# Unnormalized exponentials in the first cross-attention, the division moved onto the weighed rows

## What was changed

In the first cross-attention GpSimd no longer multiplies the exponentials by the inverse sums. TensorE turns the exponentials as they are, one step earlier. After the weighing VectorE multiplies the rows in `row_p` by the inverse sums into `y2`, and adds the residual in a second pass. The second cross-attention is as before.

```diff
@@ stage_attend
-    TT2 = TS + 2
+    TT2 = TS + 2 if enter else TS + 1
@@ gpsimd
-                    if live(s - TI):
+                    if enter and live(s - TI):
                         normalize(s - TI)
@@ vector
                 def invert(m):
                     dve.wait_ge(exp_done, m + 1)
                     dve.tensor_reduce(total[:, m % 2, :], e[:, m % ER], AX_X, ALU.add).then_inc(sum_done, 1)
-                    wait(dve, probs_done, m - 1)
+                    if enter:
+                        wait(dve, probs_done, m - 1)
                     dve.wait_ge(sum_done, m + 1)
                     dve.reciprocal(inverse[:, m % 2, :], total[:, m % 2, :]).then_inc(inverse_done, 1)
@@ vector, leave_rows, without enter
+                        dve.wait_ge(inverse_done, m + 1)
+                        dve.tensor_tensor(y2[:, m % 2, :].rearrange("p (h d) -> p h d", h=H),
+                                          row_p[:, :].rearrange("p (h d) -> p h d", h=H),
+                                          inverse[:, m % 2, :].unsqueeze(2).to_broadcast([P, H, DH]),
+                                          ALU.mult).then_inc(divided, 1)
+                        dve.wait_ge(divided, m + 1)
                         dve.wait_ge(res_loaded[m % 2], (m // 2 + 1) * 16)
-                        dve.tensor_tensor(y2[:, m % 2, :], row_p[:, :], res[:, m % 2, :], ALU.add).then_inc(y2_done, 1)
+                        dve.tensor_tensor(y2[:, m % 2, :], y2[:, m % 2, :], res[:, m % 2, :], ALU.add).then_inc(y2_done, 1)
@@ tensor
                 def turn(m, half):
-                    if half == 0:
+                    if half == 0 and enter:
                         pe.wait_ge(probs_done, m + 1)
+                    if half == 0 and not enter:
+                        pe.wait_ge(exp_done, m + 1)
```

More of the change, by code:

```diff
@@ L1248, in stage_attend @@
         else:
+            divided = st.sem("divided")
             gained = st.sem("gained")
```

## What the kernel has to compute

```python
Q = q @ Wq.T + bq
K = k @ Wk.T + bk
V = k @ Wv.T + bv
scores = jnp.einsum('bhqd,bhkd->bhqk', Q_, K_) / D_HEAD ** 0.5
if use_causal_mask:
    scores = jnp.where(causal, scores, jnp.float32(-1000000000.0))
sim = jax.nn.softmax(scores, axis=-1)
att = jnp.einsum('bhqk,bhkd->bhqd', sim, V_)
att_h = att.transpose(0, 2, 1, 3).reshape(Bq, Sq, D_MODEL)
att_h = att_h + q
att_h = _layer_norm(att_h, ln_g, ln_b)
```

## Where the time went without the edit

| what | value |
|---|---|
| time before, median of 3 | 3806.07 us (3802.38 to 3813.17) |
| the profiled execution's own time | 3806.41 us |
| its span | 3804.7 us |
| PE busy in the stretch 150 to 200 us | 47.70 of 50 us |
| DVE busy there | 39.11 us |
| ACT busy there | 35.60 us |
| POOL busy there | 36.81 us |
| granted TensorE clock there | 1.00 of full speed |

### One profiled run, no edit

How to read it: one execution, slowest core, us unless ns; L and a number is a source line. 1 busy time by engine, 2 the same in 40 slices (tenths; PEclk the granted TensorE clock), 3 DMA queues, 4 the chain that set the end, 5 groups by cost and what they waited for, 6 DMA issues and landing times. The chain is left out here.

```text
span 3804.7 us, 56387 instructions
## 1 busy us (share of the span) xinstructions
PE 3582.7 (94%) x21224; PEld 2630.3 (69%) x21224; DVE 1890.0 (50%) x3919; ACT 1448.2 (38%) x2688; POOL 1225.8 (32%) x929
## 2 busy tenths in 40 slices
PE   7996999999969988999999999978999879999999
PEld 6885888888858864445444545537888758888887
DVE  5775333333322238667666666626777633323232
ACT  4775211111122213555555555553555531111111
POOL 3775500000001102455453454545555333000000
PEclk9998999999989998999999999998999989999999
DMA  3333311111115554133223213122222132000000
GB/s 100 115 109 117 108 45 45 45 45 45 45 72 203 187 179 98 46 82 87 53 64 96 70 47 88 29 80 63 70 78 76 45 114 81 34 33 33 33 33 23
DMA packets 227363, 286.67 MB, mean 75 GB/s; under 512 B 26390, under 2 KB 110102, under 8 KB 227120
## 3 DMA queue, kind: packets, MB, share of 16 engines
q1 hardware_dynamic: 220880, 273.42, 23.6%
q10 hardware_dynamic: 6240, 9.96, 1.0%
HBM read 173.49 MB, written 109.31 MB: 74 GB/s over the span
## 5 line engine op out<-in xcount | busy, mean ns | idle before, releaser
L972 ACT ACTIVATE sa_pt<-sa_sc 128x512 f32<-128x512 f32 (+3 forms) x1280 | 607.5, 537 | 485.8 <-PE sa_sc L1036 480.3
L384 ACT ACTIVATE ff_act_out<-ff_up,cols 128x512 f32<-128x512 f32 x256 | 176.5, 690 | 1183.9 <-PE ff_up L79 1183.9
L401 DVE CAST ff_h_hi<-ff_act_out 128x512 fp32r<-128x512 f32 x256 | 143.9, 562 | 920.1 <-ACT ff_act_out L384 920.1
L932 DVE TENSOR_REDUCE sa_part_max<-sa_mp 128x1 f32<-128x512 f32 x768 | 482.5, 683 | 155.6 <-PE sa_mp L1024 154.9
L1024 PE MATMUL sa_mp<-sa_ks,sa_qs 96*128 96x512 f32 (+3 forms) x1280 | 476.3, 391 | 28.9 <-DMA sa_qs<-qk 14.9
L1036 PE MATMUL sa_sc<-sa_qs,sa_ks 97*128 97x512 f32 (+3 forms) x1280 | 491.0, 402 | 7.3 <-ACT sa_pt L972 5.6
L1036 PEld LDWEIGHTS sa_sc<-sa_qs,sa_ks 97*128 97x128 f32 x1280 | 238.8, 190 | 296.3 <-ACT sa_pt L972 152.5
L77 PE MATMUL ff_up<-ff_x_hi,ff_w_hi 128*128 128x512 f32 x1024 | 406.7, 397 | 31.2 <-DVE ff_x_lo L227 19.9
L79 PE MATMUL ff_up<-ff_x_hi,ff_w_lo 128*128 128x512 f32 x1024 | 404.6, 395 | 0.0
L78 PE MATMUL ff_up<-ff_x_lo,ff_w_hi 128*128 128x512 f32 x1024 | 404.1, 395 | 0.0
L77 PE MATMUL ff_acc<-ff_w_hi,ff_h_hi 128*128 128x512 f32 x1024 | 401.7, 392 | 0.0
(11 more groups left out here) (174 smaller groups left out, 6412.0 us busy)
## 6 DMA issues: line engine op xcount, KB each, us to landing
sa_ks<-qk SPq DMA_DIRECT2D x90, 256.0 KB, 4.2
sa_qs<-qk SPq DMA_DIRECT2D x90, 256.0 KB, 4.6
norm_t<-at_zt SPq DMA_DIRECT2D x64, 256.0 KB, 2.8
ff_x_raw<-norm_t SPq DMA_DIRECT2D x64, 256.0 KB, 5.9
ff_y<-y_a SPq DMA_DIRECT2D x16, 1024.0 KB, 5.8
qk<-qkv_hi SPq DMA_DIRECT2D x16, 1024.0 KB, 4.2
qk<-qkv_lo SPq DMA_DIRECT2D x16, 1024.0 KB, 6.5
at_x_raw<-in_x_t SPq DMA_DIRECT2D x32, 256.0 KB, 3.6
```

The costliest lines, as they stand in the source:

```text
L384: act.activation(act_out[:, j % 2, :], up[:, j % 2, :], ACT.Gelu, bias=b1[:, j:j + 1]).then_inc(gelu_done, 1)
L401: dve.tensor_copy(h_hi[:, j % 4, :], act_out[:, j % 2, :]).then_inc(hi_done, 1)
L932: dve.tensor_reduce(found, mp[:, i % MP, 0:width], AX_X, ALU.max).then_inc(item_read, 1)
L972: act.activation(pt[:, g % PT, h, start:CH], sc[:, (g * HG + h) % SC, start:CH], ACT.Exp, scale=SCALE).then_inc(exp_done, 1)
```

## Forecast, written ahead of the run

TensorE was taken to pace the first cross-attention's steady steps, latency its drain. From 3806 us, 10 us for the steps and 6 us for the drain gave 3790, stated as 3791 us, 8 times in 10 between 3782 and 3801.

## On the chip

The kernel needs nearly the same time, 0.42% less.

The changed kernel takes 3791.94 us, the median of five runs (3787.55 to 3793.11), against 3806.07 us before (the median of five runs as well). The ratio is 0.9958 with a 95% interval of 0.9944 to 0.9973: faster by 0.4%. Its profiled execution took 3791.19 us with a span of 3789.5 us.

What follows compares the result with a forecast made beforehand.

Steps and rivals of the forecast that it cites:

- What set the pace: Steady first cross-attention: TensorE paces 9.26 us steps, losing 0.3 to 0.4 us before the second score group, 8.2 us over 20 steps.
- The size of a step's gain: Steady first cross-attention: TensorE saves about 0.4 us on some 25 steps, 9 to 10 us.
- The inverse deviation: GpSimd's small result in the first cross-attention, awaited by VectorE for 1.03 us: arrives about 1 us earlier.
- VectorE's added pass: First cross-attention: one more 512-column pass of about 0.7 us, landing before L1626, so q_lo is not late.
- The 0.80 us of idle: VectorE's idle for ScalarE before L1626 in a steady step, taken as room for the added pass of about 0.7 us.
- the strongest way to slower: First cross-attention: VectorE's added passes outgrow its idle by some 0.6 us in 32 steps, giving 3819 us; slower: chance 0.06.
- The drain: End of the first cross-attention: one latency-bound drain step of 7.6 us goes, about 6 us net.
- its return in the fill: Filling steps of the first cross-attention: the turning moved there gives some 1 to 2 us back.
- The sum: Whole kernel: 3806 - 10 - 6 = 3790 us, stated as 3791 us.
- The later stages: Stages after the first cross-attention: taken as unchanged.

## Looking back

### Why the prediction was right

The prediction was 3791 us; 3791.94 us was measured, 14.1 us below the kernel before. The main cause is that GpSimd's 2.25 us multiply no longer stands ahead of a small result, the layer norm's inverse deviation, for which VectorE, and behind it TensorE, waited: a step of the first cross-attention takes 8.78 us in place of 9.25 us, 10.74 us over 23 steps. Most of what this stage gained besides comes from one drain step fewer. The steps of the prediction, one by one.

**What set the pace: right.** It said that TensorE paces the steady part of the first cross-attention, and that it loses time before the second score group since VectorE empties the score banks late, VectorE being late for GpSimd's inverse deviation, and GpSimd for its 2.25 us multiply. With the multiply merely left out of the old kernel, together with the waits for it, a step took 8.78 us in place of 9.25 us, as in the changed kernel; with a multiply of that size put back into the changed kernel it took 9.71 us, TensorE's scores waited 0.68 us a step, and the kernel was slower than before (3815.63 us against 3807.72 us in the same session). In that last kernel TensorE does not wait for the multiply itself, so the cost comes by GpSimd's queue and not by TensorE's turning having waited for its result. It is slower than the kernel before because GpSimd's first addition for the output there collides with VectorE's new addition and takes 1.73 us in place of 1.28 us. With the turning put back by one step alone, the step stayed 8.78 us, so the move has no part in it.

**The size of a step's gain: right, a little small.** It took 0.4 us on 25 steps, 10 us. The gain is 0.47 us on 23 steps, 10.74 us. The missing part is seen at the matmul behind the gap. Before, the first score matmul started 0.53 us after the last projection matmul (158.61 and 159.14 us) and the second 0.23 us later (159.37 us); now these distances are 0.12 and 0.14 us. That is 0.41 us ahead of the first score matmul and 0.09 us more to the next one. These two rows of the kernel before stand on either side of that first score matmul:

```profile
158.61 0.28 PE L79 MATMUL at_q_p<-at_zq_hi,at_wq_lo 128*128 128x256 f32 x1
...
159.37 0.30 PE L78 MATMUL at_sc<-at_k_lo,at_q_hi 128*128 128x308 f32 x1
```

The inverse deviation was to come about 1 us earlier. Against TensorE's last projection matmul it came 0.84 us earlier (1.47 us ahead of it before, 2.31 us now), and against the end of the reciprocal only 0.42 us: GpSimd lost its 2.25 us multiply, but it now waits 1.58 us for VectorE's variance, which the longer passes delay.

**VectorE's added pass: right that it is free in a step, mis-sized.** The added pass was put at 0.7 us, from the old one. The two passes take 0.68 and 1.20 us against the old 0.68 us, so 1.20 us were added. The multiply from PSUM costs what it was said to; the addition of two SBUF tiles takes 0.69 us alone and 1.20 us in most steps, because GpSimd's addition for the output runs at that time, and it ends 0.55 us after GpSimd's in every step where they overlap. With the addition reading PSUM it took 0.69 us under the same GpSimd operation. The Trainium skill, "SBUF — State Buffer", section "Who interferes with whom", says that a VectorE instruction with two SBUF inputs contends with a GpSimd instruction that reads SBUF. The traces agree in both directions (VectorE's 0.69 us became 1.20 us, and GpSimd's 1.28 us became 1.73 us where VectorE came first).

The mis-sized term did no harm because VectorE had more room than the 0.80 us that was counted. The 0.80 us of idle before VectorE makes q_lo, the low part of the queries, are used up, but the inverse deviation, for which it had waited 1.03 us, now comes with 0.17 us of waiting, and the subtraction still ends 0.57 us before TensorE needs the banks. So the strongest way to slower, VectorE setting the pace because its added work outgrows the 0.80 us, had its first half right (1.2 us were added) and not its second. That VectorE does not set the pace is shown by the kernel whose addition reads PSUM: VectorE's work in a step was 0.5 us shorter there, and the step stayed 8.77 us. A third pass of 0.68 us left the step at 8.77 us too, but it only filled time in which the addition had waited for GpSimd, so by how much VectorE could still grow is known from the 0.57 us alone.

**The drain: right, its return in the fill uncertain.** It said that one drain step of 7.6 us goes and that 1 to 2 us come back in the fill, 6 us net. With the turning alone put back by one step, the drain was 49.21 us in place of 42.62 us, 6.6 us longer, and the fill and the steps 0.8 us shorter (the last tile's q_lo started at 301.12 us against 301.95 us): 5.8 us net at the next stage's first load. The time was 3798.1 us. Step 9 started 1.17 us earlier with the turning put back, which is the size that was said; but between the changed kernel and the two variants that turn at the same place (addition from PSUM, third pass) it moved by 0.32 and 3.05 us too, so one trace each does not settle the return in the fill.

**The sum.** From the runs, in the first stage: 13.1 us from relieving GpSimd (361.93 to 348.84 us with the multiply left out), 1.5 us lost outside the steady steps with VectorE's longer passes (348.84 to 350.33 us; how much of it is the clock is not shown), and 5.8 us from the shorter pipeline (to 344.57 us), together 17.4 us against 16 us predicted. The 10.4 to 10.8 us of the steady steps repeat in every run without the multiply; the split of the rest is uncertain by some 2 us, since the granted clock differed in the drains (with the turning put back a group of turns took 1.58 us in place of 1.04 us). The measured medians differ by 14.1 us, and the interval of the ratio, 0.27% to 0.56%, is 10 to 21 us. The forecast of 3791 us thus met a stage that gained 1.4 us more and a remainder that gave some back; that it met the time within 1 us is in part luck. The later stages were taken as unchanged, and their code is. But in the profiled executions the second cross-attention took 539.9 us from its first load of att_t, the input that it projects, to the next stage's first load, and 534.9 us before; in its last part the granted clock was 0.83 in a stretch of 20 us (2965 to 2985 us) where at the same place it had been 1.00.

What stays open: whether the shift of the stages makes such clock changes more or less likely. The second cross-attention took 540.2 us with the turning put back, 534.9 us with the multiply left out of the old kernel, 534.8 us with a multiply put back on GpSimd, 533.6 us with the addition reading PSUM and 530.2 us with the third pass, with one trace each. So the 10 us between the changed kernel and the kernels with the addition reading PSUM (3781.94 us) and with the third pass (3782.04 us) are not explained by their edits: in the first stage the profiled executions differ by 3 and 5 us, clock included, and in the unchanged second cross-attention by another 6 and 10 us.

### What to carry to other kernels

An engine that is not the busiest can still hold up the one that sets the pace (GpSimd was busy for a third of the whole kernel, and for 36.81 of 50 us in this stage, TensorE for 47.70 us): what counts is what stands in its queue ahead of the small result that others wait for, here a 2.25 us multiply ahead of the 0.55 us operation that makes the inverse deviation. When work moves from one engine to another, price it at the place where it lands: look at what the receiving engine waits for there, and at what its neighbour does with the same memory. One step taken out of a software pipeline saves one drain step, less what the fill takes back, once and not per tile (here 5.8 us in all).

### What the runs showed of the hardware

- The wait of VectorE and GpSimd for each other stands inside the duration of the instruction, not as idle time before it. In the changed kernel all overlapped additions ended 0.54 to 0.56 us after GpSimd's, whether they took 0.92 us or 1.29 us; where nothing overlapped, in the fill and in the last full steps, they took 0.69 us. Since an addition alone takes 0.69 us and the late one ended 0.55 us after GpSimd's, about 0.14 us of it passed beside GpSimd's. In the kernel with a multiply put back on GpSimd, GpSimd's addition, second there, ended 1.14 us after VectorE's and takes 1.28 us alone, 0.14 us again. The Trainium skill, "SBUF — State Buffer", section "SBUF: two separate sides", describes the ports that the two engines share as an exclusive lock: whoever starts first has it for the whole instruction, and the other blocks fully. These rows agree but for the 0.14 us.
- The granted clock alone made one drain step 2 us longer: it took 9.46 us in the changed kernel, with two groups of turns at 1.92 and 1.99 us, and 7.44 us with turns at 1.04 and 1.10 us, both in the kernel whose addition reads PSUM and in the one with the turning put back. Ahead of these steps TensorE had idled in waits for ScalarE of 0.66 and 1.5 us in all three.
- The kernel's runs scatter with the mean granted clock: with a third pass of VectorE they lie from 3776.47 us (clock 0.976) to 3795.57 us (clock 0.969), wider than the gain under study. The usual length of a steady step, at full clock, repeats within 0.01 us (8.77 or 8.78 us in the five kernels without the multiply).
